# Second products of a routed feed-forward, regrouped by features in three rounded passes

**Profile.** One profiled execution on the slowest core, in us unless ns is written; L12 is line 12 of the kernel. 1 busy time (PEld: TensorE's weight loads), 2 busy tenths in 40 slices (PEclk: granted clock), 3 DMA queues, 4 the chain that ended last, 5 costly groups with the idle time before them and its releaser, 6 DMA issues.

```text
span 255.8 us, 4933 instructions
## 1 busy us (share of the span) xinstructions
PE 228.1 (89%) x1718; PEld 184.6 (72%) x1718; DVE 173.8 (68%) x487; ACT 137.3 (54%) x438; POOL 76.5 (30%) x116
## 2 busy tenths in 40 slices
PE   0977999999999988999999897898789859999994
PEld 0554488888998855778887785676677648777884
DVE  2788998436532467766767667785798796786553
ACT  2386764564582667776677666656562312723220
POOL 4133584001300055355555534243551111000000
PEclk9999999999999999999999999999999999999999
DMA  6970000000000500000000000002000000000101
GB/s 208 371 321 1 3 0 1 3 0 0 3 0 3 184 1 1 4 3 0 3 0 4 0 4 0 0 3 94 3 0 1 0 3 0 0 4 0 41 3 41
DMA packets 3084, 8.36 MB, mean 33 GB/s; under 512 B 610, under 2 KB 1012, under 8 KB 3060
## 3 DMA queue, kind: packets, MB, share of 16 engines
q1 hardware_dynamic: 2772, 7.72, 8.3%
q10 hardware_dynamic: 288, 0.33, 0.4%
HBM read 7.52 MB, written 0.52 MB: 31 GB/s over the span
## 4 chain that ended last, share of the span: by engine, by line
PE 61%; DVE 22%; ACT 7%; issue 5%; POOL 2%; DMA 1%; DVEq 0%; POOLq 0%; ACTq 0%
PE bank L649 9%; PE bank L476 8%; PE bank L478 7%; PE bank L477 7%; PE bank L703 4%; PE bank L730 4%; PE bank L809 4%; PE bank L694 4%; PE bank L717 3%; DVE stats L1201 3%; ACT ctx L1088 2%; DVE xh L1216 2%; DVE kT L1552 1%; DVE kT L1546 1%; ACT tiles L943 1%
## 5 line engine op out<-in xcount | busy, mean ns | idle before, releaser
L926 ACT ACTIVATE tiles<-bank 128x512 f32<-128x512 f32 x34 | 20.9, 615 | 29.2 <-PE bank L478 24.8
L1433 DVE COPY turned_raw<-bank 128x512 f32<-128x512 f32 x32 | 21.9, 685 | 19.4 <-PE bank L703 19.2
L363 POOL TENSOR_TENSOR rstd<-ve,mhalf 128x4 f32<-128x4 f32 x12 | 12.2, 1018 | 55.3 <-DVE ve L1206 55.3
L1096 ACT ACTIVATE kT<-bank,cols 128x512 f32<-128x512 f32 x18 | 12.4, 687 | 30.3 <-PE bank L478 30.3
L476 PE MATMUL bank<-turned,ups 128*128 128x512 f32 x60 | 28.1, 468 | 0.0
L1043 ACT ACTIVATE tiles<-bank,cols 128x512 f32<-128x512 f32 x24 | 16.5, 688 | 20.5 <-PE bank L478 20.2
L649 PE MATMUL bank<-w,tiles 128*128 128x128 f32 x192 | 25.5, 277 | 0.0
L649 PEld LDWEIGHTS bank<-w,tiles 128*128 128x128 f32 x192 | 24.3, 191 | 1.7 <-issue 0.2
L478 PE MATMUL bank<-turned,ups 128*128 128x512 f32 x60 | 23.7, 394 | 0.0
L477 PE MATMUL bank<-turned,ups 128*128 128x512 f32 x60 | 23.5, 392 | 0.0
L1088 ACT ACTIVATE ctx<-bank,nm 128x128 f32<-128x128 f32 x64 | 22.5, 384 | 1.0 <-PE bank L703 1.0
(11 more groups left out here) (229 smaller groups left out, 533.7 us busy)
## 6 DMA issues: line engine op xcount, KB each, us to landing
ups_raw<-in_we SPq DMA_DIRECT2D x2, 576.0 KB, 4.1
ups_raw<-in_w SPq DMA_DIRECT2D x1, 768.0 KB, 9.8
w<-in_w SPq DMA_DIRECT2D x1, 768.0 KB, 11.9
late_raw<-in_we SPq DMA_DIRECT2D x1, 576.0 KB, 3.7
xr<-in_x SPq DMA_DIRECT2D x2, 256.0 KB, 4.0
ctx<-in_ctx SPq DMA_DIRECT2D x1, 512.0 KB, 6.7
late_raw<-in_wkT SPq DMA_DIRECT2D x1, 512.0 KB, 7.5
ups_raw<-in_wvT SPq DMA_DIRECT2D x1, 512.0 KB, 10.3
```

Of the source, the lines that this page charges most:

```text
L926: return act.activation(dst, src, ACT.Copy, **kw)
L1433: dve.tensor_copy(pT[s % 2][r], bank[4][:, :]).then_inc(pT_sb, 1)
```

**Starting point.**

| | before |
|---|---|
| median of 3 runs | 260.64 us (259.67 to 261.31) |
| profiled execution, its time / its span | 257.6 us / 255.8 us |
| busy, share of the span | TensorE 89%, VectorE 68%, ScalarE 54%, GpSimd 30% |
| down products of this feed-forward (L649) | 192 records, 25.5 us busy |
| relu of a unit (L1043, ScalarE) | x24, 688 ns each, 20.5 us idle before them, 20.2 of it for TensorE |
| copies of a bank to a tile (L926, ScalarE) | x34, 615 ns each |
| granted TensorE clock | full in all 40 slices |

**Reference program.**

```python
def _L0_ffn_ref(x, gate_w, w1, b1, w2, b2, sw1, sb1, sw2, sb2):
    xf = x.reshape(-1, D)                                   # 1024 x 128
    gate_probs = softmax(xf @ gate_w.T)
    one_hot = jax.nn.one_hot(argmax(gate_probs), 2)
    masked = xf[None] * one_hot.T[:, :, None]
    h = relu(einsum('end,edh->enh', masked, w1) + b1[:, None, :])      # hidden 512
    expert_out = einsum('enh,ehd->end', h, w2) + b2[:, None, :]        # the second products
    shared = relu(xf @ sw1 + sb1) @ sw2 + sb2
    return (expert_out.sum(axis=0) + shared).reshape(B, S, D)

x = x + tanh(g_xattn[0]) * _L0_xattn_ref(_layernorm(x), ctx, ...)
x = x + tanh(g_ffn[0])   * _L0_ffn_ref(_layernorm(x), ...)             # the change is here
x = x + tanh(g_xattn[1]) * _L1_xattn_ref(_layernorm(x), ctx, ...)
x = x + tanh(g_ffn[1])   * _L1_ffn_ref(_layernorm(x), ...)
```

**Patch.** The down product of a unit is turned round: the weights w2 are the stationary operand and the hidden features (512 columns) move, as one fp32r product in three passes (high x high, high x low, low x high). The result adds up by features in the group's bank, so at a group's end ScalarE copies the bank out, TensorE turns it back with four transposes into another bank, and VectorE's output step reads that. For the parts, ScalarE copies each unit's hidden tile into a rounded high part after the relu, and VectorE subtracts it from the tile for the low part; the high parts of w2 are copied by ScalarE (three copies) and the low parts subtracted by GpSimd. The places of some loads move: w2's high part takes the space where the value weights and later the weights we3 were loaded, so the value weights are loaded to v and the load of we3 waits until all down units are done. VectorE's row maximum of the third step is moved ahead of the second group's output.

```diff
@@ -128,9 +128,9 @@
         w1s = [ups[:, k * 12:k * 12 + 12, :] for k in range(2)]
         we1s, we3s = ([ups[:, (2 * m + k) * (EC + 1):(2 * m + k + 1) * (EC + 1), :] for k in range(2)]
                       for m in range(2))
-        wvT = ups_raw[:, 24:32, :]
-
-        w2 = sb("w2", [P, 3 * FC, P])
+        wvT = v[:, GB - 1, :, :]
+        w2, w2l = both("w2", [P, 3 * FC, P])
+        w2s = [ups[:, 24:36, :], w2l]
 
         w1raw, we1raw, we3raw = ups_raw[:, 12:24, :], ups_raw[:, 9:18, :], ups_raw[:, 27:36, :]
         turned_raw, turned = both("turned", [P, 12 * N])
@@ -152,7 +152,8 @@
         gd = sb("gd", [P, GB])
         m0 = sb("m0", [P, GB])
 
-        tiles = sb("tiles", [P, 8 * N])
+        tiles, tiles_r = both("tiles", [P, 8 * N])
+        spare = sb("spare", [P, 2 * N], fp32r)
         free = [tiles[:, k * N:(k + 1) * N] for k in range(8)]
         xT, krT = free[0:2], free[2:4]
         sm, p0 = ([t.rearrange("p (b n) -> p b n", b=GB) for t in free[k:k + 2]] for k in (4, 6))
@@ -164,6 +165,8 @@
         fT = [[pair(3 * g + k) for k in range(3)] for g in range(NG)]
 
         hraw = free[0:4]
+        hl = [tiles_r[:, k * N:(k + 1) * N] for k in range(4)]
+        hh = [t[:, k * N:(k + 1) * N] for t, k in ((tiles_r, 6), (tiles_r, 7), (spare, 0), (spare, 1))]
         gtmp = ctxT[:, 0:N].rearrange("p (b n) -> p b n", b=GB)
 
         cn = sb("cn", [P, B, P])
@@ -243,7 +246,8 @@
         x3_hi = sem("x3_hi")
         fm_ready = sem("fm_ready")
         fT_full, fT_sb = sem("fT_full"), sem("fT_sb")
-        up_full, h_raw = sem("up_full"), sem("h_raw")
+        up_full, h_raw, h_hi, h_lo = sem("up_full"), sem("h_raw"), sem("h_hi"), sem("h_lo")
+        w2_hi, w2_lo, yt_sb, yt_full = sem("w2_hi"), sem("w2_lo"), sem("yt_sb"), sem("yt_full")
         dn_done = sem("dn_done")
         xb2_ready, x2_ready = sem("xb2_ready"), sem("x2_ready")
         cn_raw = sem("cn_raw")
@@ -333,6 +337,7 @@
             sp.dma_start(be2[:, :], be2_in).then_inc(ld["small"], 16)
             sp.wait_ge(up_full, 24)
             sp.dma_start(we1raw, we1_in).then_inc(ld["moe"], 16)
+            sp.wait_ge(dn_done, 24)
             sp.dma_start(we3raw, we3_in).then_inc(ld["moe"], 16)
             sp.wait_ge(misc_full, misc_uses("k_7"))
             sp.dma_start(we2, we2_in).then_inc(ld["we2"], 16)
@@ -392,6 +397,12 @@
                     power()
             power()
 
+            def second_low(n, k):
+                pool.wait_ge(w2_hi, n + 1)
+                low(w2s, w2, slice(4 * k, 4 * k + 4), (w2_lo, 1))
+
+            second_low(0, 2)
+
             put(pool.memset(maskb[:, :], 0.0), False, late_consts)
             put(pool.memset(selr[:, :].bitcast(fp32), 0.0), True, late_consts)
             for half in range(2):
@@ -427,7 +438,9 @@
                                        op=ALU.mult).then_inc(pn_ready, 1)
 
             mlp_bias(0)
+            second_low(1, 0)
             mlp_bias(1)
+            second_low(2, 1)
             power()
             power()
             attention_input(0)
@@ -639,17 +652,21 @@
 
             def mlp_down(u):
                 g, j = divmod(u, 12)
-                pe.wait_ge(h_raw, u + 1)
+                pe.wait_ge(h_lo, u + 1)
                 if u == 0:
-                    pe.wait_ge(ld["w2"], 16)
                     pe.wait_ge(*side_read("k5"))
                 if u == 12:
                     pe.wait_ge(*side_read("v7"))
-                for b in range(GB):
-                    mm = pe.matmul(bank[6 + g][:, b * P:(b + 1) * P], hraw[u % 4][:, b * P:(b + 1) * P],
-                                   w2[:, (j + 8) % 12, :], start=(j == b == 0), stop=(j == 11),
-                                   skip_group_check=True)
-                mm.then_inc(dn_done, 1)
+                if u in (0, 4, 8):
+                    pe.wait_ge(w2_lo, u // 4 + 1)
+                product(bank[6 + g][:, :], [w[:, (j + 8) % 12, :] for w in w2s], [hh[u % 4], hl[u % 4]],
+                        start=(j == 0), stop=(j == 11)).then_inc(dn_done, 1)
+
+            def mlp_turn(g):
+                pe.wait_ge(yt_sb, g + 1)
+                for b in range(GB):
+                    mm = pe.transpose(bank[1 + 5 * g][:, b * P:(b + 1) * P], raw[g][:, b * P:(b + 1) * P], ident[:, :])
+                mm.then_inc(yt_full, 1)
 
             def attention_rows(g):
                 if g == 0:
@@ -709,7 +726,7 @@
                 if s:
                     pe.wait_ge(oT_sb, s)
                 else:
-                    pe.wait_ge(x2_ready, 1)
+                    pe.wait_ge(x2_ready, 2)
                 for b in range(GB):
                     batch = slice(b * P, (b + 1) * P)
                     for r in range(2):
@@ -855,12 +872,16 @@
                     scores(1)
                 if u == 25:
                     second_unit("k", 1)
+                if u == 15:
+                    mlp_turn(0)
                 if u >= LAG:
                     mlp_down(u - LAG)
             query(2)
             for k in range(AHEAD, STEPS + 2):
                 if k < STEPS:
                     scores(k)
+                if k == 2:
+                    mlp_turn(1)
                 if k >= 3:
                     attend(k - 3)
                 for kind, n in UNITS.get(k, []):
@@ -1042,6 +1063,16 @@
                     act.wait_ge(dn_done, u - 3)
                 act.activation(hraw[u % 4], bank[up_bank(u)][:, :], ACT.Relu,
                                bias=col(C_B1 + (u % 12 + 8) % 12)).then_inc(h_raw, 1)
+                act.wait_ge(h_raw, u + 1)
+                copy(hh[u % 4], hraw[u % 4]).then_inc(h_hi, 1)
+
+            def second_high(k):
+                act.wait_ge(ld["w2"], 16)
+                high(w2s, w2, slice(4 * k, 4 * k + 4), (w2_hi, 1))
+
+            def mlp_copy(g):
+                act.wait_ge(dn_done, 12 * (g + 1))
+                copy(raw[g], bank[6 + g][:, :]).then_inc(yt_sb, 1)
 
             def attention_rows(g):
                 if g == 0:
@@ -1112,11 +1143,16 @@
                     half, b = divmod(n, GB)
                     copy(v[:, b, 4 * half:4 * half + 4, :], b4(5)).then_inc(misc_read, 1)
 
+            second_high(2)
             for u in range(24):
                 if u == 3:
                     rows_out(0, 1)
                     rows_out(0, 2)
                 hidden(u)
+                if u in (4, 8):
+                    second_high(u // 4 - 1)
+                if u == 14:
+                    mlp_copy(0)
                 if u == 7:
                     rows_out(1, 0)
                 if u == 9:
@@ -1139,6 +1175,7 @@
                     null_score_copy(0)
             query_out(1)
             probabilities(0)
+            mlp_copy(1)
             query_out(2)
             for k in range(AHEAD, STEPS + 2):
                 if 1 <= k <= STEPS:
@@ -1343,13 +1380,17 @@
             spread(rows_of(1), 1.0, EPS0)
 
             def mlp_output(g):
-                dve.wait_ge(dn_done, 12 * (g + 1))
+                dve.wait_ge(yt_full, g + 1)
                 dve.wait_ge(xb2_ready, g + 1)
-                dve.scalar_tensor_tensor(xr[:, GRP[g], :], b4(6 + g), tg[:, 2:3], xr[:, GRP[g], :],
+                dve.scalar_tensor_tensor(xr[:, GRP[g], :], b4(1 + 5 * g), tg[:, 2:3], xr[:, GRP[g], :],
                                          op0=ALU.mult, op1=ALU.add).then_inc(x2_ready, 1)
                 dve.wait_ge(x2_ready, g + 1)
 
                 spread(rows_of(g), 1.0 + EPS1, EPS0 * EPS1)
+
+            def hidden_low(u):
+                dve.wait_ge(h_hi, u + 1)
+                dve.tensor_tensor(hl[u % 4], hraw[u % 4], hh[u % 4].bitcast(fp32), op=ALU.subtract).then_inc(h_lo, 1)
 
             def attention_norm(g):
                 scaled(rows_of(g), lambda b: xh[g][:, b, :], (xh_ready, 1))
@@ -1393,6 +1434,7 @@
                 if u == 12:
                     spread(ctx_of(1), 1.0, EPS1)
                     scaled(ctx_of(1), cn_of(1), (cn_raw, 1))
+                hidden_low(u)
                 if u == 15:
                     mlp_output(0)
                 if u == 17:
@@ -1568,10 +1610,10 @@
             for k in range(AHEAD, STEPS + 2):
                 if 2 <= k < STEPS + 1:
                     sums(k - 2)
+                if k < STEPS:
+                    shift(k)
                 if k == 2:
                     mlp_output(1)
-                if k < STEPS:
-                    shift(k)
                 if k == 13:
                     moe_spread(0)
                 if k not in UNITS_ACT:
```

**Estimate beforehand.** TensorE was taken to bound the kernel while the first feed-forward runs, with ScalarE's exponentials bounding afterwards. Stalls of 8 us, partly overlapping, against 4.2 us gained gave about +3.5 us: 264.0 us, range 260.3 to 267.5.

**Effect.** Change in run time: +4.9%.

The changed kernel took 273.52 us (270.72 to 275.80, 4 runs), the kernel before 260.15 us beside it; the ratio is 1.0492, with an interval of 1.0366 to 1.0617. The ratio leaves out the slowest of the four runs, which was in the slow state, and is taken from means, so it is a little under 273.52 divided by 260.15. The forecast was 264.0 us, 260.3 to 267.5. The profiled execution took 270.72 us with a span of 268.9 us, 13.1 us more than before.

A forecast was written before the change was run, and what follows sets the result against it.

The forecast's parts named there:

- 4.2 us gained on TensorE: While the first feed-forward runs: 24 down units save 4.6 us, less 0.4 us for the first group's turn.
- three stalls: TensorE waits at value weights, first group's norm and first query because VectorE works in order; 8 us, partly overlapping.
- The step: First feed-forward on TensorE: a down unit falls from 0.89 to about 0.70 us; 24 units save 4.6 us.
- the early one: Value weights' low part: five subtractions ahead start it about 3.4 us later; TensorE's weight turn stalls about 3.2 us.
- the first group's norm: Norm behind copy back, turn and unit 17's subtraction: ends 6 to 7 us after the turn; stall about 1.8 us.
- the rows that the first query needs: Attention rows' low part stands behind unit 20's subtraction, and the first query needs it: about 2.7 us of waiting.
- cost little: Second group's copy and turn, after the first feed-forward, fall beside the third query; no size given.
- The failed step: Whole kernel: 8 us of partly overlapping stalls against 4.2 us gained, about +3.5 us.
- The way to the other side: Null products absorb early backlog, units 17 and 20 cause no wait: near 257.5 us; faster by over 1% 0.09.

**Why the kernel became slower, and by more than forecast.**

The forecast was a loss of about 3.5 us, from 4.2 us gained on TensorE and three stalls, together about 8 us, because VectorE works in order. The kernel lost 13.4 us, 260.15 to 273.52 us (ratio 1.0492).

**The main cause: the 24 subtractions on VectorE.** With them left out, and all else of the change kept, the kernel took 262.84 us instead of 273.52 us: 10.7 of the 13.4 us (9.7 us by the ratios, each to the kernel before beside it). With ScalarE's 24 copies left out too it took 261.52 us, 1.3 us less, a step that the intervals do not separate from noise. Part of the 10.7 us is clock: between single executions at equal mean clock (0.987 both, or 0.981 both) the subtractions cost 7.1 to 8.5 us, and TensorE's idle time up to the third query fell by 7.6 us without them (12.07 to 4.44). What is left, 0.5% above the kernel before (1.0007 to 1.0096), is the gain of the passes and what the turn, w2's parts and the clock take from it; the turn and w2's high parts have no run of their own.

**Why 16.5 us more work on an engine with room cost so much.** Up to the third query VectorE was busy for 38.24 of 65.26 us before and for 54.77 of 75.82 us after, so it has idle time in both. Two things made TensorE wait. One is occupation early on, where VectorE was full: 24 subtractions that wait for nobody and feed nobody, added to the kernel before, cost 4.3 us (ratio 1.0151, 1.0079 to 1.0223), with a wait of 2.3 us at the query weights. The other is coupling: a real subtraction waits for ScalarE's copy of its unit, and everything behind it waits too. The copy of unit 15 was done only at 73.4 us, VectorE had stood idle for 2.91 us by then, and this held up an output step and a norm that TensorE then waited 2.8 us for; another 2.8 us passed before the first query in the same way. The free subtractions made neither wait.

**The passes: right for one unit, too high in the sum.** The step was 0.89 us of a down unit against 0.70 us, 4.2 us in all with 0.4 us for the turn. An up and a down unit back to back take 1.58 us before, and 1.39 us after, so the 0.19 us is there (the starts of two up units, one down unit between them; before, then after):

```profile
67.19 0.47 PE L476 MATMUL bank<-turned,ups 128*128 128x512 f32 x1
68.77 0.47 PE L476 MATMUL bank<-turned,ups 128*128 128x512 f32 x1
```

```profile
73.06 0.39 PE L489 MATMUL bank<-turned,ups 128*128 128x512 f32 x1
74.45 0.40 PE L489 MATMUL bank<-turned,ups 128*128 128x512 f32 x1
```

But it is not there in every unit. Counted from start to start, the 24 up and 24 down units took 40.4 us before and 37.2 us with copies and subtractions left out: 3.2 us less, not 4.6. A first fp32r pass took 0.32 us behind a plain fp32 product and 0.23 us behind another fp32r pass. Before, an up unit that followed a plain down product paid this; in the new form it pays no more, but in 10 of the 24 units a plain fp32 turn or score product stands just ahead of the down product, which pays instead. The turn of the first group took 0.58 us. Also, even without copies and subtractions, the stretch up to the third query was only 0.45 us shorter than before (64.81 against 65.26 us): busy time fell by 3.0 us and 2.6 us of it went into new waits, 1.3 us of them for the query weights' low part and 0.9 us for the norm.

**The three stalls: right places and sign, the early one too small.** The forecast gave 3.2 us of waiting at the value weights' low part, 1.8 us at the first group's norm and 2.7 us at the rows that the first query needs. The early one came sooner as well, at the query weights: two of the subtractions stand ahead of them and took 2.25 us instead of 1.4 us, with GpSimd at work beside them, and one of VectorE's small copies ahead of those took 2.93 us instead of 1.04. The second turn of the value weights started at 49.34 us instead of 44.42 us, so the early place cost 4.9 us, the half clock behind the first wait included. For the norm TensorE waited 2.8 us and not 1.8; what held it was the subtraction of unit 15, ahead of the output step, and not that of unit 17, which ran while VectorE had to wait for GpSimd anyway. 0.9 us of this wait stays without any subtraction, where the copy-back and the turn still stand ahead of the norm. At the first query it was 2.8 us against 2.7.

**What the sum did not hold.** First, smaller waits of 2.8 us beside those of the three places: 1.2 us for a value copy, 0.4 us for a low part of the context rows, and 0.7 and 0.5 us for ScalarE, which the copies made late. Second, the clock. The first wait was followed by some 3 us at 1.2 GHz, and the last stretch had another such spell; length times one less the mean clock gives 1.5 and 1.7 us. The kernel before has such spells too: of 13 executions one took 257.63 us at a mean clock of 1.000, eight took 258.2 to 259.3 us at 0.993, two 259.9 and 260.7 us at 0.987, and two 261.3 us at 0.980. The changed kernel's four were at 0.969 to 0.987, 0.980 in the mean against 0.991 of the 13. By these rows a hundredth of mean clock goes with about 1.8 us, so of the 13.4 us some 2 us may be clock, an estimate. Third, "cost little" for the second group's copy and turn: the stretch from the third query to the first projection grew by 1.2 us, with the subtractions and without (18.24 and 18.25 us against 17.00). That the copy and turn make it was not shown by a run of its own: the row maximum, which moved ahead of the second output, lies in the same stretch.

The failed step is thus the sum, in two of its terms. The stalls were put at 8 us and came to 11.8 us of added idle time up to the third query. The gain on TensorE was put at 4.2 us, and its busy time there fell by only 1.3 us in the changed kernel, clock spell included, and by 3.0 us at full clock. Behind the third query two stretches grew as well: by 1.2 us the one with the second group's copy and turn, which were put at little, and by 1.3 us the last one, with the clock, which had no term. The way to the other side, that the long null products absorb the early backlog, did not happen: the wait came ahead of them.

**Is it the order or the amount?** Both. The same subtractions moved behind what TensorE needs (the first reordered kernel) gave 267.62 us, and with another early one and four small operations moved as well 265.95 us: the idle time fell from 12.07 to 7.80 and 7.23 us. The remaining 2.3% (1.0161 to 1.0295) did not go in either of these two orders, which does not show that no order or no longer distance between up and down units would take it.

**The clock.** In the changed kernel TensorE was busy for 0.77 and 0.40 us in two stretches of 2 us, and the granted clock then fell to 0.50 until about 41 us; in the first reordered kernel it stayed at 0.50 for 6 us behind a wait of 3.6 us. The two other waits of 2.8 us, ending at 80 and 86 us, were followed by no such spell; in the kernel without w2's low part the first of these two was followed by one (0.50 from 84 to 86 us). The Trainium skill, TensorE: Matmul & The Clock Gate, section "What's actually happening", says that a gate sets the clock by how busy TensorE has recently been, between the same two levels; the first of these rows agrees, and the others show that a wait of that length alone does not decide it.

**GpSimd beside VectorE.** A 64x8 copy on VectorE took 2.93 us in the changed kernel, where GpSimd's subtraction for w2 and two memsets ran beside it one after the other, and 1.04 us before and in the kernel without w2's low part, where one memset ran beside it. The Trainium skill, SBUF — State Buffer, section "SBUF: two separate sides", says that VectorE and GpSimd share a port pair, and that a VectorE operation in a two-port mode, or one with two inputs in SBUF against a GpSimd operation that reads SBUF, holds it or blocks for a whole instruction. The copy's end at 34.64 us beside the second memset's end at 34.61 us agrees with blocking; in which mode the copy ran is not shown. What it did to the early wait is shown by when the query weights' low part started: at 33.59 us before, at 34.67 us with GpSimd's work for w2 but no subtraction of hidden tiles, at 35.82 us with free subtractions but none of GpSimd's new work, and at 36.87 us with both, where taking GpSimd's work away again gave 35.75 us. So of 3.3 us of delay about 2.2 us are VectorE's own new work and 1.1 us are GpSimd's. Without w2's low part the wait there fell from 2.8 to 1.6 us; what that is worth in time stays open, as the clock was lower in that run (274.53 us).

**Open.** Of the short waits that are left in the better order, those of 0.7 and 0.5 us for ScalarE are due to its copies, as they are in no trace without the copies; the others were not taken apart. A place for the subtractions on another engine was not tried, nor more than three units between an up and its down product. The two kernels without hidden low parts compute a less exact result, so they show what the parts cost and are no way out.

**What to carry to other kernels.**

Before a product is split into rounded parts, price the parts and not the passes: here a unit saved at most 0.19 us on TensorE and asked for 0.63 us on ScalarE and 0.69 us on VectorE, on programs that run in order. For each new instruction on an engine that is off the critical path, look for what stands behind it that the busy engine needs, and for what it waits for itself; an idle share of 40% does not protect against either. A first wait of a few microseconds on TensorE can also cost the clock behind it, so add that to the bad side of the range. Look as well at what stands ahead of each shortened product: here ten of 24 saved less, as a product of another kind stood before them.

**What the runs showed of the hardware that was not expected.**

Small VectorE operations stretch when GpSimd works beside them: a 128x16 cast took 0.17 us in the changed kernel (44.96 us) and 1.26 us in the first reordered one (43.73 us), where GpSimd added a bias row to 128x512 elements at that time; that cast and GpSimd's operation both ended at 45.0 us. Two subtractions with both operands in SBUF took 2.25 us beside GpSimd's selects, in the kernel before with free subtractions too, while the same engine's low part of the query weights, with one operand in a bank, took 0.68 us in the same place.

A first fp32r pass of 128x512 took 0.32 us behind a plain fp32 product and 0.23 us behind another fp32r pass, before and after.

The mean granted clock differs between executions of one kernel (1.000 to 0.980 before), and the time follows it, 257.6 to 261.3 us.
